# Cross-attention with scores taken twice: by queries for the maxima, by keys for the exponentials

## What was changed

The scores are computed twice. The first scores take only the high parts, two heads at a time in the two halves of the partitions, with queries on the output's partitions; VectorE reduces them to the negated maxima in bfloat16. TensorE transposes the maxima, ScalarE writes them as rows, and a DMA places them as an extra row of the stacked queries, against a constant row in the keys. The second scores then come out with keys on the partitions and the maximum already subtracted, and one exponential per head of 128 x 1024 writes the probabilities in the form in which the product with the values reads them. The transposes of the probabilities and the copies of them from PSUM are gone. The sums over the keys are made by GpSimd (four blocks added to one) and by a matmul with ones, and VectorE divides the 64-wide outputs in place of the 512-wide probabilities. Normalising moves from VectorE to ScalarE, the low part of the outputs from VectorE to GpSimd. The first scores, maxima and projections of batch b + 1 now run in the steps of the second scores of batch b, with the inputs of batch b + 2 behind them; `v`, `kvh` and `kvl` have two buffers. The sequence of rounds has one more at its start.

Of the diff the added lines that matter follow; nearly all removed lines are left out, since they stand in the kernel above.

```diff
-        prob = env.sb("prob", [P, 2, QT, KV])
...
-        pT = env.sb("pT", [P, 4, KT, S])
+        qs1 = env.sb("qs1", [P, H2, S], F16)
+        qs2 = env.sb("qs2", [K2, H2, S], F16)
+        ks1 = env.sb("ks1", [P, H2, KV], F16)
+        ks2 = env.sb("ks2", [K2, H2, KV], F16)
+        v = env.sb("v", [P, 2, KT, INNER])
+        nm = env.sb("nm", [P, 2, QT, HALF], BF16)
+        mrow = env.sb("mrow", [HALF, 2, S], F16)
+        prob = env.sb("prob", [P, 4, KT, S])
+        half_sum = env.sb("half_sum", [P, 2, S])
+        key_sum = env.sb("key_sum", [P, 4, S])
+        rec = env.sb("rec", [P, S])
+        on = env.sb("on", [P, 2, S])
...
-        ps_s = [env.psum(f"s{i}") for i in range(2)]
-        ps_t = [env.psum(f"t{i}") for i in range(2)]
+        ps_s = env.psum("s", 2)
+        ps_t = env.psum("t", 2)
...
+        def batches(engine, body):
+            for b in (-1, 0):
+                body(b, b % 2, b >= 0, True, True, b > 0)
+            with engine.Fori(0, 6) as i:
+                body(2 * i + 1, 1, True, True, True, True)
+                body(2 * i + 2, 0, True, True, True, True)
+            for b in range(B - 3, B):
+                body(b, b % 2, True, b + 1 < B, b + 2 < B, True)
...
+                if isinstance(b, int) and b == 0:
+                    sp.wait_ge(k_low.sem, k_low.at(2 * g + 2))
+                else:
+                    sp.wait_ge(t_ps.sem, t_ps.at(8 * b - (0 if g else 3)))
                 for hh in range(2):
                     own = slice(DH2 * hh, DH2 * hh + DH2)
...
+                    for dst, src in ((qs1[0:DH2], qp[own, 2 * g:2 * g + 2, 0, :]),
+                                     (qs1[DH2:P], qp[own, 2 * g:2 * g + 2, 1, :]),
+                                     (qs2[0:DH2], qp[own, 2 * g:2 * g + 2, 0, :]),
+                                     (ks1[0:DH2], kp[own, 2 * g:2 * g + 2, 0, :]),
+                                     (ks1[DH2:P], kp[own, 2 * g:2 * g + 2, 0, :]),
+                                     (ks2[0:DH2], kp[own, 2 * g:2 * g + 2, 1, :])):
+                        sp.dma_start(dst[:, 4 * g:4 * g + 4, :].rearrange("p (j h) s -> p h j s", h=2)[:, hh], src
                                      ).then_inc(stacked[g].sem, 16)
...
+            def place_maxima(b, half):
+                sp.wait_ge(mrow_ready.sem, mrow_ready.at(2 * b + half + 1))
+                sp.dma_start(qs2[DH2:K2, HALF * half:HALF * half + HALF, :], mrow[:, half, :]
+                             ).then_inc(placed[half].sem, 16)
+            def body(b, par, second, first, ahead, before):
+                if second:
+                    stack(b, 1)
+                    place_maxima(b, 1)
+                if first:
+                    stack(b + 1, 0)
+                    place_maxima(b + 1, 0)
+            batches(sp, body)
...
+            def maxima(b, u):
+                j, qt = divmod(u, QT)
+                dve.wait_ge(s_ps.sem, s_ps.at(8 * b + u + 1))
+                if u % 4 == 0:
+                    dve.wait_ge(mT_ps.sem, mT_ps.at(2 * b + u // 4 - 1))
+                nc.vector.tensor_reduce(nm[:, j // 2, qt, 2 * (j % 2):2 * (j % 2) + 2], ps_s[:], AX, ALU.max, negate=True
+                                        ).then_inc(max_ready.sem, 1)
+            def divide(b, j):
+                dve.wait_ge(o_ps.sem, o_ps.at(4 * b + j + 1))
+                nc.vector.reciprocal(rec[:], ps_o[:, S:2 * S]).then_inc(rec_ready.sem, 1)
+                dve.wait_ge(rec_ready.sem, rec_ready.at(4 * b + j + 1))
+                dve.wait_ge(ol_ready.sem, ol_ready.at(4 * b + j - 1))
+                nc.vector.scalar_tensor_tensor(on[:, j % 2, :], ps_o[:, 0:S], A_SCALE, rec[:], ALU.mult, ALU.mult
+                                               ).then_inc(on_ready.sem, 1)
...
+            def add_keys(b, h):
+                pool.wait_ge(exp_done.sem, exp_done.at(8 * b + h + 1))
+                pool.wait_ge(key_sum_ready.sem, key_sum_ready.at(8 * b + h))
+                nc.gpsimd.tensor_tensor(half_sum[:], prob[:, h % 4, 0:2, :], prob[:, h % 4, 2:4, :], ALU.add
+                                        ).then_inc(half_ready.sem, 1)
+                pool.wait_ge(half_ready.sem, half_ready.at(8 * b + h + 1))
+                pool.wait_ge(o_ps.sem, o_ps.at(4 * b + h // 2 - 1))
+                nc.gpsimd.tensor_tensor(key_sum[:, h % 4, :], half_sum[:, 0, :], half_sum[:, 1, :], ALU.add
+                                        ).then_inc(key_sum_ready.sem, 1)
+            def low_output(b, j):
+                pool.wait_ge(oh_ready.sem, oh_ready.at(4 * b + j + 1))
+                nc.gpsimd.tensor_tensor(ol[:, j, :], on[:, j % 2, :], oh[:, j, :], ALU.subtract
+                                        ).then_inc(ol_ready.sem, 1)
...
+            def maxima_rows(b, half):
+                act.wait_ge(mT_ps.sem, mT_ps.at(2 * b + half + 1))
+                act.wait_ge(placed[half].sem, placed[half].at(16 * b))
+                nc.scalar.activation(mrow[:, half, :], ps_m[0:HALF, 0:S], ACT.Copy, scale=1.0 / M_SCALE
+                                     ).then_inc(mrow_ready.sem, 1)
             def exponentials(b, h):
...
+                act.wait_ge(t_ps.sem, t_ps.at(8 * b + h + 1))
                 act.wait_ge(o_ps.sem, o_ps.at(4 * b + h // 2 - 1))
...
+                nc.scalar.activation(prob[:, h % 4].rearrange("p k s -> p (k s)"), ps_t[:].rearrange("p a s -> p (a s)"),
+                                     ACT.Exp, scale=S_SCALE2).then_inc(exp_done.sem, 1)
+            def high_output(b, j):
+                act.wait_ge(on_ready.sem, on_ready.at(4 * b + j + 1))
                 act.wait_ge(out_ps.sem, out_ps.at(b))
...
+                nc.scalar.activation(oh[:, j, :], on[:, j % 2, :], ACT.Copy).then_inc(oh_ready.sem, 1)
...
+            def first_scores(b, u):
+                j, qt = divmod(u, QT)
+                if qt == 0:
+                    pe.wait_ge(q_high.sem, q_high.at(4 * b + j + 1))
+                    pe.wait_ge(k_high.sem, k_high.at(4 * b + j + 1))
+                pe.wait_ge(max_ready.sem, max_ready.at(8 * b + u))
+                for hh in range(2):
+                    own = slice(DH2 * hh, DH2 * hh + DH2)
+                    ins = pe.matmul(ps_s[:, hh, :], qp[own, j, 0, qt * P:(qt + 1) * P], kp[own, j, 0, :],
+                                    start=True, stop=True, skip_group_check=True)
                 ins.then_inc(s_ps.sem, 1)
...
+            def transpose_maxima(b, half):
+                pe.wait_ge(max_ready.sem, max_ready.at(8 * b + 4 * half + 4))
+                if half:
+                    pe.wait_ge(mrow_ready.sem, mrow_ready.at(2 * b + 1))
+                elif isinstance(b, int) and b == B - 1:
+                    pe.wait_ge(x_done.sem, x_done.at(b - 1))
+                else:
+                    pe.wait_ge(kvT_ready.sem, kvT_ready.at(4 * b + 8))
+                for t in range(QT):
+                    ins = pe.matmul(ps_m[0:HALF, t * P:(t + 1) * P], nm[:, half, t, :], ident_b[:],
+                                    start=True, stop=True, skip_group_check=True)
+                ins.then_inc(mT_ps.sem, 1)
+            def second_scores(b, h):
+                if h % HALF == 0:
+                    pe.wait_ge(stacked[h // HALF].sem, stacked[h // HALF].at(192 * (b + 1)))
+                    pe.wait_ge(placed[h // HALF].sem, placed[h // HALF].at(16 * (b + 1)))
+                pe.wait_ge(exp_done.sem, exp_done.at(8 * b + h))
+                for kt in range(KT):
+                    cols = slice((kt % 2) * S, (kt % 2 + 1) * S)
+                    for n, (k, q) in enumerate(((ks1, qs1), (ks2, qs2))):
+                        ins = pe.matmul(ps_t[:, kt // 2, cols], k[:, h, kt * P:(kt + 1) * P], q[:, h, :],
+                                        start=(n == 0), stop=(n == 1), skip_group_check=True)
+                ins.then_inc(t_ps.sem, 1)
+            def values(b, par, j):
                 if j == 0:
                     pe.wait_ge(v_ready.sem, v_ready.at(4 * b + 4))
...
+                pe.wait_ge(exp_done.sem, exp_done.at(8 * b + 2 * j + 2))
+                pe.wait_ge(on_ready.sem, on_ready.at(4 * b + j))
                 for kt in range(KT):
                     for hh in range(2):
                         h = 2 * j + hh
...
+                        pe.matmul(ps_o[DH2 * hh:DH2 * hh + DH2, 0:S], v[:, par, kt, h * DH2:(h + 1) * DH2],
+                                  prob[:, h % 4, kt, :], start=(kt == 0), stop=(kt == KT - 1), skip_group_check=True)
+                pe.wait_ge(key_sum_ready.sem, key_sum_ready.at(8 * b + 2 * j + 2))
+                for hh in range(2):
+                    ins = pe.matmul(ps_o[DH2 * hh:DH2 * hh + DH2, S:2 * S], ones[:], key_sum[:, (2 * j + hh) % 4, :],
+                                    start=True, stop=True, skip_group_check=True)
                 ins.then_inc(o_ps.sem, 1)
...
+            def body(b, par, second, first, ahead, before):
                 for u in range(H2):
+                    if second:
```

(263 more changed lines are left out.)

214 lines of the change are left out of this document (101 added, 113 removed).

## The computation

```python
def _layernorm(x, axis=-1, eps=1e-05):
    m = jnp.mean(x, axis=axis, keepdims=True)
    v = jnp.var(x, axis=axis, keepdims=True)
    return (x - m) / jnp.sqrt(v + eps)
...
    def _L0_xattn_ref(x, latents, ln_media_w, ln_media_b, ln_lat_w, ln_lat_b, Wq, Wk, Wv, Wout):
        H, Dh = (8, 64)
        scale = Dh ** (-0.5)
        b, Nz, D = latents.shape
        xn = layer_norm(x, ln_media_w, ln_media_b)
        zn = layer_norm(latents, ln_lat_w, ln_lat_b)
        q = (zn @ Wq).reshape(b, Nz, H, Dh).transpose(0, 2, 1, 3)
        kv_in = jnp.concatenate([xn, zn], axis=1)
        F = kv_in.shape[1]
        k = (kv_in @ Wk).reshape(b, F, H, Dh).transpose(0, 2, 1, 3)
        v = (kv_in @ Wv).reshape(b, F, H, Dh).transpose(0, 2, 1, 3)
        sim = jnp.einsum('bhqd,bhfd->bhqf', q * scale, k)
        alphas = jax.nn.softmax(sim, axis=-1)
        out = jnp.einsum('bhqf,bhfd->bhqd', alphas, v)
        out = out.transpose(0, 2, 1, 3).reshape(b, Nz, H * Dh)
        return out @ Wout
...
    x = x + _L0_attn_ref(_layernorm(x, axis=-1), L0_attn_w_qkv, ...)
    x = x + _L0_xattn_ref(ctx_1024, _layernorm(x, axis=-1), L0_xattn_ln_media_w, ...)
    x = x + _L0_ffn_ref(_layernorm(x, axis=-1), L0_ffn_Wm, ...)
    return x
```

## Baseline

| | |
|---|---|
| time, median of 3 executions | 1818.04 us (1814.59 to 1824.85) |
| the profiled execution: time, span | 1822.42 us, 1820.6 us |
| busy over the span: TensorE matmul, VectorE, ScalarE, GpSimd | 89%, 67%, 68%, 23% |
| 600 to 640 us: TensorE, VectorE, ScalarE, GpSimd busy | 38.57, 34.14, 25.63, 2.32 us of 40 |
| 600 to 640 us: granted TensorE clock, share of the DMA engines | 1.00, 0.32 |
| 500 to 980 us: TensorE's transposes waiting for the divided probabilities | 14.9 us, 24 times |

### Profiler output for the unedited kernel

How to read it: one execution, slowest core, us unless ns; L and a number is a source line. 1 busy time by engine, 2 the same in 40 slices (tenths; PEclk the granted TensorE clock), 3 DMA queues, 4 the chain that set the end, 5 groups by cost and what they waited for, 6 DMA issues and landing times. The chain is left out here.

```text
span 1820.6 us, 39096 instructions
## 1 busy us (share of the span) xinstructions
PE 1616.1 (89%) x11360; PEld 813.7 (45%) x11360; DVE 1215.4 (67%) x2553; ACT 1238.3 (68%) x2551; POOL 415.2 (23%) x329
## 2 busy tenths in 40 slices
PE   2799999957999999999999974899898999999997
PEld 1466666523555656656665642223232323233222
DVE  5677777745888888888888874274645556373733
ACT  2466666644666666666666643799797988889894
POOL 3323333201000000000000000243343334334333
PEclk8899999987999999999999995999999999999998
DMA  6111111112223333322223313555545554545563
GB/s 222 49 39 37 40 37 39 41 48 58 59 58 64 79 63 79 61 58 58 58 58 76 69 36 71 127 122 125 125 122 122 124 124 116 134 112 131 125 141 70
DMA packets 141961, 153.57 MB, mean 84 GB/s; under 512 B 23331, under 2 KB 90547, under 8 KB 141878
## 3 DMA queue, kind: packets, MB, share of 16 engines
q1 hardware_dynamic: 140726, 150.55, 36.1%
q10 hardware_dynamic: 1152, 2.10, 0.4%
HBM read 87.42 MB, written 10.50 MB: 54 GB/s over the span
## 5 line engine op out<-in xcount | busy, mean ns | idle before, releaser
L1724 ACT ACTIVATE p_act_out<-p_ps_u 128x512 f32<-128x512 f32 x1024 | 519.5, 611 | 69.5 <-PE p_ps_u L1815 66.5
L1602 DVE SCALAR_TENSOR_TENSOR p_pr<-p_ps_e,p_b2c,p_gb 128x512 f32<-128x512 f32 x256 | 189.5, 749 | 321.8 <-PE p_ps_e L1823 245.4
L1815 PE MATMUL p_ps_u<-p_hx,p_w 99*128 99x512 f16 x1024 | 281.1, 387 | 17.2 <-ACT p_act_out L1724 8.9
L1823 PE MATMUL p_ps_e<-p_act_out,p_w 128*32 128x512 f32 x2048 | 276.9, 613 | 19.6 <-DVE p_pr L1602 19.1
L1091 ACT ACTIVATE p_prob<-p_ps_s,p_nmax 128x512 f32<-128x512 f32 x256 | 175.3, 685 | 156.8 <-DVE p_nmax L950 154.3
L1493 POOL TENSOR_TENSOR p_half<-p_pr 128x1024 f32<-128x1024 f32 x64 | 151.2, 2363 | 381.7 <-DVE p_pr L1602 377.6
L947 DVE TENSOR_REDUCE p_smax<-p_ps_s 128x1 f32<-128x512 f32 x256 | 175.9, 687 | 46.4 <-PE p_ps_s L1195 46.4
L353 DVE TENSOR_REDUCE p_nm<-p_ps_s 128x4 bf16<-128x1024 f32 x128 | 157.4, 1230 | 69.4 <-PE p_ps_s L636 63.6
L1815 PEld LDWEIGHTS p_ps_u<-p_hx,p_w 99*128 99x128 f16 x1024 | 91.7, 99 | 236.9 <-ACT p_act_out L1724 162.7
L1038 POOL TENSOR_TENSOR p_kvl<-p_kvT,p_kvh 128x512 f16<-128x512 f32 x32 | 39.5, 1237 | 625.0 <-ACT p_kvh L1070 625.0
L1207 PE MATMUL p_ps_t<-ident,p_prob 128*128 128x128 f32 x1024 | 155.6, 275 | 21.7 <-DVE p_prob L959 19.4
(11 more groups left out here) (187 smaller groups left out, 2611.0 us busy)
## 6 DMA issues: line engine op xcount, KB each, us to landing
p_gb<-gates_t SPq DMA_DIRECT2D x256, 256.0 KB, 5.6
p_ks<-p_kp SPq DMA_DIRECT2D x128, 256.0 KB, 3.6
p_qs<-p_qp SPq DMA_DIRECT2D x128, 64.0 KB, 2.9
p_qs<-p_parts SPq DMA_DIRECT2D x192, 32.0 KB, 2.0
p_ks<-p_parts SPq DMA_DIRECT2D x192, 32.0 KB, 2.0
p_hx<-h_parts SPq DMA_DIRECT2D x192, 32.0 KB, 1.9
C<-in_ctx_dram SPq DMA_DIRECT2D x4, 1024.0 KB, 9.6
out_dram<-p_y SPq DMA_DIRECT2D x16, 256.0 KB, 2.2
```

Of the source, the lines that this page charges most:

```text
L1602: nc.vector.scalar_tensor_tensor(pr[:, h % 2, g, :], ps_e[n % 2][:], b2c[:, g:g + 1], gb[:, h % 2, g, :], ALU.add, ALU.mult).then_inc(pr_r ...
L1724: nc.scalar.activation(act_out[:, i % 8, :], ps_u[i % 4][:], ACT.Gelu, scale=1.0 / (H_SCALE * W_SCALE)).then_inc(gelu_done.sem, 1)
L1815: pe.matmul(ps_u[i % 4][:], w1[:, e, :], hx[:, h, :], start=True, stop=True).then_inc(u_ps.sem, 1)
L1823: ins = pe.matmul(ps_e[n % 2][HD * j:HD * (j + 1), :], w2[:, 4 * g + j, :], act_out[:, (4 * n + j) % 8, :], start=True, stop=True, skip_gr ...
```

## A guess before measuring

TensorE was taken as the bound: 15 full rounds at 36.5 us a batch (547 us) plus two partial rounds make 587 against 642; three 2 us projections leave the prologue. About 61 us less: 1757 us, range 1730 to 1792.

## Timing with the edit

Slower: a run takes 2.0% more time than it did.

The kernel after the change takes 1851.97 us (median of 4, 1849.57 to 1856.09) against 1817.27 us before: 1.0198 times the time, 95% interval 1.0171 to 1.0225. It is slower by some 35 us, where about 61 us less had been forecast. The profiled execution has a span of 1852.3 us.

What follows compares the result with a forecast made beforehand.

Steps and rivals of the forecast that it cites:

- term for new waits: Cross-attention rounds: 0.6 us a batch of new waits, included in the 36.5 us a batch.
- What TensorE gains: Cross-attention, per batch: TensorE 1.4 to 3.1 us shorter, 1.2 us of waiting gone; 36.5 us against 40.2.
- VectorE's part: Cross-attention, per batch: eight maxima of 1.23 us and about 9 us more, not near 36 us.
- about 9 us more: VectorE's work per cross-attention batch beside its eight maxima of 1.23 us.
- The way to be slower: Single buffers for first and second scores could stall eight steps by 1 us, ending at 1860 us; slower: chance 0.08.
- The ends: First and last partial rounds of cross-attention, some 20 us each; three projections of 2 us leave the prologue.

## Afterwards

### Why the prediction was wrong

The forecast was 1757 us; it came to 1852 us, slower than before, an outcome that had been given a chance of 0.08. The main cause: VectorE's reciprocal of 128x256 sums takes 1.75 us and stands in VectorE's order behind the low parts of the next projection, while TensorE's product of the next pair of heads may not start before the divided output of this pair has been read out of the one PSUM bank. TensorE waited 4.8 us a batch for it. With the division moved one step earlier and nothing else changed the kernel took 1758 us; with a 0.42 us instruction in place of the reciprocal, in the old place (the outputs are then not divided), 1777 us.

The step of the forecast that failed is its term for new waits, 0.6 us a batch, for which it gave no other ground than that no other engine's sum of work comes near TensorE's. In its place the runs showed 4.8 us of waits a batch and, behind them, 1.3 us lost to a lower clock, for which the forecast had no term.

Point by point:

- What TensorE gains. The forecast took 7.0 us of transposes away per batch, added 1.8 to 3.5 us of first scores, 1.9 us of sums and 0.2 us for the maxima, and came to 36.5 us a batch with 0.6 us of new waits. The work is right: the first scores take 8 times 0.32 us, 2.6 us, the sums 4 times about 0.55 us, 2.2 us, and with the division earlier TensorE is busy for 539.59 of 540 us at 36.5 us a batch. That this meets the forecast to the tenth is in part luck: its own terms give 36.5 to 38.2 us, it took the lower end, with 1.8 us of first scores, and the 0.6 us of waits that it added are not there once the division is early. In the kernel as changed a batch takes 42.65 us. Fifteen rounds of 6.15 us more are 92 of the 95 us by which the forecast missed.

- VectorE's part, on which the failed step rested. The forecast gave VectorE eight maxima of 1.23 us and "about 9 us more", and set its sum against 36 us. Of those 9 us the low parts (four times 0.42 and 0.69 us), the write of `x` (0.68 us) and the statistics (0.74 us) take 5.9 us, which leaves less than 0.8 us for each of the four divisions: room for two passes of 0.42 us at most. The forecast does not list them, but it can hardly have held more than the price of a plain pass for the reciprocal. A division takes 1.75 + 0.42 us. The trace of before had its price. Its groups of reciprocals between 100 and 1000 us (shape, count, then busy us and mean ns):

```profile
L957 DVE RECIPROCAL p_rinv<-p_rsum 128x1 f32<-128x1 f32 x222 | 34.4, 155 | 0.2 <-ACT p_prob L1091 0.2
L361 DVE RECIPROCAL p_rinv<-p_ps_m 128x16 f32<-128x16 f32 x30 | 7.5, 249 | 7.5 <-PE p_ps_m L697 7.5
L94 DVE RECIPROCAL p_rstd<-p_rstd 128x64 f32<-128x64 f32 x1 | 0.6, 553 | 0.3 <-ACT p_rstd L1050 0.3
```

  From 155 ns for one column and 249 ns for 16 comes (249 - 155) / 15 = 6.3 ns a column, and so 155 + 255 x 6.3 = 1.76 us for 256. The same columns of a two-operand pass took 0.42 us. The Trainium skill ("VectorE: DVE Perf Modes", section "First, the fixed hardware budget") says that the reciprocal runs as a hardware iterative divide with a repeat count of 8; it gives no time for it. What the trace shows fits an operation that iterates: 6.3 ns a column, while the two-operand pass grows from 0.42 to 0.69 us over 256 more columns, 1.05 ns each, a factor of 6.

- Sum against order. Even with the right price VectorE's sum is 23.1 us a batch (346.21 us busy in 639 us of the full rounds, those in which one batch's second scores run beside the next batch's first scores), far from 36.5. So the price alone would not have changed the step: that none of the other engines comes near was true and no answer. With one bank for the product the question is when the divided output is there. At the old place the reciprocal waits for the low parts, which wait for ScalarE's high parts, which wait for TensorE's own projection of the same step (between 520 and 1000 us VectorE waited 44 times for ScalarE's high parts of the keys, and ScalarE 44 times for their projection); the product that it frees comes early in the next step. Neither cause is enough alone: a short instruction in the late place left 0.9 us a batch (1777 us), the long one in the early place left nothing (1758 us), and two reciprocals in the late place made it 2021 us. No run tried a second bank for the product.

- The way to be slower. The forecast named the single buffers of the first and second scores, a stall of 1 us in each of eight steps, 44 us a batch, 1860 us (by its own numbers nearer 1870: fifteen rounds of 44 us and 40 us of ends against 642, less the 6 us of the prologue). The end is near the measured time by luck, since the place was another: TensorE's matmuls did not wait once for the maxima or the exponentials between 520 and 1000 us, and TensorE lost its time four times a batch at the buffer that was not named.

- The ends. The forecast gave some 20 us each to a first and a last partial round, and took 6 us off the prologue. The first full round starts at 445.8 us, 12.4 us later than the first scores of before, where 14 were forecast; from the first to the last group of the last batch's second scores (1085.62 to 1110.9 us) pass 25 us in place of 20. From the last scores to the last write of `x` it is then about as long as before, 12 us against 11. The ends together add some 4 us to the forecast, little beside the 92 us of the rounds.

- The clock. The waits also cost speed: the mean granted clock of the full rounds was 0.97 against 1.00 with the division moved, and TensorE was busy for 37.8 us a batch in place of 36.5 for the same matmuls. So waits and clock (4.8 + 1.3) make up the 6.15 us. The loss sits behind the longest of the four waits: between 500 and 1085 us every product behind a wait of 1.2 us or less took 1.95 us, while the 13 products behind a wait of 2.0 to 2.3 us took from 1.95 us (five of them) to 3.42 us. One of the slow ones, with a granted clock of 0.59 from 661 to 664 us:

```profile
660.61 2.81 PE L1317 MATMUL p_ps_o<-p_prob,p_v 128*64 128x256 f32 x16 [2.14 <-DVE p_on L986]
```

### What to carry to other kernels

Price every new instruction from a row of its own operation, and where only other widths are there, from the slope between two of them; a reciprocal is not a pass like the others. When an operation that frees a shared buffer moves to another place in an engine's fixed order, find when its input is ready, what stands ahead of it there, and when the next writer needs the buffer; an engine that is idle for nearly half of the time can still be late at that one point. If a large rewrite comes out slower, look first for the one wait on the bounding engine: here a move of a few lines turned 2% slower into 3.6% faster.

### What the runs showed of the hardware

A reciprocal on VectorE costs 155 ns for one column and about 6.25 ns for each further one, from SBUF (553 ns for 64) and from PSUM (249 ns for 16, 1749 ns for 256) alike. TensorE's clock turned a wait into a larger loss. With the reciprocal made twice, the products behind waits of 1.95 to 3.84 us ran at close to half speed between 520 and 1000 us (3.3 to 3.6 us in place of 1.95; granted clock 0.54 and 0.56 over two of them, close to the lower of the two levels, 1.2 and 2.4 GHz), so doubling the reciprocal cost 11 us a batch for 7 us of added work. With one reciprocal a wait of 2.0 to 2.3 us was followed by a slow product in eight of 13 batches and by one at full speed in five: the same wait did not always cost the same. Waits of 0.9 us, with the short instruction, left the clock at 1.00.
